# A mixture of eight experts: every token through all of them, or sorted blocks of each token's two choices

## What was changed

Layer 2 of each half (512 tokens, 1024 pairs of token and expert) is computed for the chosen experts alone. The pairs are given places in a list sorted by expert, where each expert's part is rounded up to whole blocks of 128 rows, so that 15 blocks hold any case (`SLOT_BLOCKS`). GpSimd writes the token rows to these places in DRAM by 8 indirect DMAs for each half, the sync queue reads them back, TensorE transposes them, and each block is multiplied with its own expert's weights (0.5 MB, read from DRAM for each block into one of 8 buffers, at an address that depends on the data) in fp32 without high and low parts. Each block's rows go to DRAM by an indirect DMA (30 in all) into the order of the tokens and are read back once for each half; VectorE weighs them with the gates. The routing (largest logits, ranks in each expert, bounds of the blocks) is new work in small operations on VectorE and TensorE. In layer 0 the next tile's up product is no longer issued ahead of this tile's transposes, and half 0's score products now stand behind the last block. The core of the diff:

```diff
-LAG, SLOTS = 3, 4
-WSLOTS = 16
+WSLOTS, MSLOTS = 16, 8
+TSLOTS = WSLOTS // J
+TOPK = 2
+SLOT_BLOCKS = (TOPK * HALF + E * (P - 1)) // P
+XG = 4
+GROUPS = (SLOT_BLOCKS + XG - 1) // XG
+ROWS = TOPK * HALF
+DX = D + 1
+HID, EO = 3, 8
 ...
+        xg_d = nc.dram_tensor("xg_rows", (SLOT_BLOCKS * P, DX), F32).ap()
+        y_d = [nc.dram_tensor(f"y_rows{hv}", (ROWS + SLOT_BLOCKS * P, D), F32).ap() for hv in range(2)]
 ...
-        HID_BANK, GATE_BANK, Y_BANK = (0, 1, 3), (6, 5), ((2, 4), (7, 4))
-        YTM_BANK, N3_BANK = (2, 0), (6, 1)
+        ROUTE_BANK = NT_BANK
+        HID_BANK, XG_BANK, Y_BANK = (0, 1, 3), 5, ((4, 2), (4, 7))
 ...
+            def weights(g):
+                k = g % MSLOTS
+                if g == 0 or g == SLOT_BLOCKS:
+                    sp.wait_ge(expert_ready, g // SLOT_BLOCKS + 1)
+                if g >= MSLOTS:
+                    sp.wait_ge(down_done, g - MSLOTS + 1)
+                else:
+                    sp.wait_ge(o_done, (B - WSLOTS + k) // J + 1)
+                e = sp.value_load(expert_of[0:1, g:g + 1], min_val=0, max_val=E - 1)
+                sp.dma_start(l0_w[:, k, 0:F], w1_d[:, bass.ds(e * F, F)]).then_inc(d_moe[k], 16)
+                sp.dma_start(l0_w[:, k, F:2 * F], w2_d[:, bass.ds(e * F, F)]).then_inc(d_moe[k], 16)
+            def gathered(hv):
+                sp.wait_ge(d_spread[hv], 16 * TOPK * 4)
+                if hv:
+                    sp.wait_ge(xg_turned, GROUPS)
+                    sp.wait_ge(back_ready, 1)
+                src = xg_d.rearrange("(b p) d -> p b d", p=P)
+                sp.dma_start(xg[:, 0:XG, :], src[:, 0:XG, :]).then_inc(d_xg[hv], 16)
+                sp.dma_start(xg[:, XG:SLOT_BLOCKS, :], src[:, XG:SLOT_BLOCKS, :]).then_inc(d_xg[hv], 16)
+            def returned(hv):
+                last = SLOT_BLOCKS * (hv + 1)
+                for k in range(EO):
+                    sp.wait_ge(d_yrow[k], 16 * len(range(k, last, EO)))
+                if hv:
+                    sp.wait_ge(rows_added, 1)
+                sp.dma_start(yk[:, :, :, :], y_d[hv][0:ROWS, :].rearrange("(k t p) d -> p k t d", k=TOPK, p=P))\
+                    .then_inc(d_yk[hv], 16)
+            for g in range(NBLK):
+                if g == 3:
+                    gathered(0)
+                if g == MSLOTS:
+                    sp.wait_ge(o_done, T)
+                    sp.dma_start(bias[:, :, :, :, :], fside_d).then_inc(d_bias, 16)
+                if g == SLOT_BLOCKS + 4:
+                    gathered(1)
+                if g == SLOT_BLOCKS + MSLOTS:
+                    returned(0)
+                weights(g)
+            returned(1)
             for hv in range(2):
 ...
+            def spread(hv, i):
+                if i == 0:
+                    pool.wait_ge(d_zero, 16)
+                    pool.wait_ge(place_ready, hv + 1)
+                    if hv:
+                        pool.wait_ge(d_xg[0], 32)
+                pool.wait_ge(hfx_ready, TOPK * hv + i // 4 + 1)
+                pool.indirect_dma_start(xg_d[:, :], bass.IndirectOffsetOnAxis(ap=place_u[:, i:i + 1], axis=0),
+                                        hfx[:, i // 4, i % 4, :], None).then_inc(d_spread[hv], 16)
+            def give_back(g):
+                hv, k = slot_block(g)
+                if k == 0:
+                    pool.wait_ge(back_ready, hv + 1)
+                pool.wait_ge(eo_ready, g + 1)
+                pool.indirect_dma_start(y_d[hv][:, :], bass.IndirectOffsetOnAxis(ap=back_u[:, hv, k:k + 1], axis=0),
+                                        eo[:, g % EO, :], None).then_inc(d_yrow[g % EO], 16)
+            for t in range(T):
                 row_norm(t, 0)
-                if t == T - 3:
+                if t >= T - 2:
+                    for i in range(2):
+                        spread(0, 4 * (t - T + 2) + i)
+                row_norm(t, 1)
+                if t == 4:
                     token_norm(0)
-                row_norm(t, 1)
-            w1_lo_part(0)
-            w1_lo_part(1)
+                if t >= T - 2:
+                    for i in range(2, 4):
+                        spread(0, 4 * (t - T + 2) + i)
+            token_norm(1)
 ...
+            for g in range(NBLK):
+                give_back(g)
+                if g == 4:
+                    for i in range(TOPK * 4):
+                        spread(1, i)
+                if g == 9:
+                    pool.wait_ge(o_done, T)
                     pool.memset(vb[0][:, :, :], 0.0).then_inc(v_zeroed, 1)
+                if g == 10:
                     mask_scores()
+                if g in range(11, 15):
+                    add_mask(0, g - 11)
+                if g == SLOT_BLOCKS + 4:
                     norms(0)
+                if g in range(SLOT_BLOCKS + 8, SLOT_BLOCKS + 12):
+                    add_mask(1, g - SLOT_BLOCKS - 8)
+            pool.wait_ge(up_done, NBLK)
             pool.memset(vb[1][:, :, :], 0.0).then_inc(v_zeroed, 1)
+            subtract(0, 0)
+            subtract(0, 1)
+            subtract(0, 2)
+            subtract(0, 3)
 ...
+            def rows_out(hv):
+                act.wait_ge(hf_turned, hv + 1)
+                act.wait_ge(consts_ready, 1)
+                if hv:
+                    act.wait_ge(d_spread[0], 16 * TOPK * 4)
+                for k in range(TOPK):
+                    act.activation(hfx[:, k, :, 0:D], by_tile(bank[ROUTE_BANK[hv]][:, :]), ACT.Copy).then_inc(hfx_ready, 1)
 ...
+            def gathered(hv, j):
+                n = min(XG, SLOT_BLOCKS - j * XG) * P
+                act.wait_ge(xg_turned, GROUPS * hv + j + 1)
+                if hv:
+                    act.wait_ge(up_done, min(XG * (j + 1), SLOT_BLOCKS))
+                act.activation(xg_t[:, j * XG * P:j * XG * P + n], bank[XG_BANK][:, 0:n], ACT.Copy).then_inc(xg_t_ready, 1)
+            def relu(g):
+                hv, k = slot_block(g)
+                act.wait_ge(up_done, g + 1)
+                if k == 0:
+                    act.wait_ge(b1_col_ready, hv + 1)
+                if g >= HID:
+                    act.wait_ge(down_done, g - HID + 1)
+                for c in range(C):
+                    w = slice(c * P, (c + 1) * P)
+                    act.activation(hid[:, g % HID, w], bank[HID_BANK[g % 3]][:, w], ACT.Relu,
+                                   bias=b1_col[:, hv, c, k:k + 1]).then_inc(relu_ready, 1)
+            def expert_out(g):
+                hv, k = slot_block(g)
+                act.wait_ge(down_done, g + 1)
+                if g >= EO:
+                    act.wait_ge(d_yrow[g % EO], 16 * (g // EO))
+                act.activation(eo[:, g % EO, :], bank[Y_BANK[hv][g % 2]][:, 0:D], ACT.Copy).then_inc(eo_ready, 1)
 ...
+            def ways_back(hv):
+                dve.wait_ge(d_xg[hv], 32)
+                owner = xg[:, :, D]
+                link(dve.scalar_tensor_tensor(back[:, 0, :], owner, float(ROWS * hv), spare[:, :], ALU.is_le, ALU.mult))
+                link(dve.tensor_scalar(back[:, 1, :], owner, -float(ROWS * hv + 1), 0.0, ALU.add, ALU.max))
+                dve.tensor_tensor(back_u[:, hv, :], back[:, 0, :], back[:, 1, :], ALU.add).then_inc(back_ready, 1)
 ...
+            for t in range(T):
+                residual(t)
+                if t == 4:
+                    center(0)
+                if t == 5:
+                    choose_first(0)
+                if t == 6:
+                    places(0)
+                residual_norm(t)
+                rotate(t)
+                if t == 4:
+                    token_variance(0)
+                if t == 5:
+                    choose_second(0)
+                if t == 6:
+                    experts(0)
+                rotate_norm(t)
+                if t == 4:
                     affine_rows(0)
                 if t == 5:
+                    count_blocks(0)
+            gates(0)
+            center(1)
+            ways_back(0)
+            token_variance(1)
+            affine_rows(1)
+            dve.wait_ge(d_spread[0], 16 * TOPK * 4)
+            owners = hfx[:, :, :, D].rearrange("p k t -> p (k t)")
+            dve.tensor_scalar(owners, owners, float(ROWS), None, ALU.add).then_inc(consts_ready, 1)
+            choose_first(1)
+            add_y_bias(0)
+            choose_second(1)
+            count_blocks(1)
+            places(1)
+            experts(1)
+            gates(1)
+            ways_back(1)
+            add_y_bias(1)
 ...
-                link(dve.tensor_tensor(rows, rows, by_tile(bank[YTM_BANK[hv]][:, :]), ALU.add))
+                dve.wait_ge(d_yk[hv], 16)
+                for k in range(TOPK):
+                    for i in range(4):
+                        ins = dve.scalar_tensor_tensor(rows[:, i, :], yk[:, k, i, :], gate[:, hv, k, i:i + 1], rows[:, i, :],
+                                                       ALU.mult, ALU.add)
+                    if k == 0:
+                        link(ins)
+                then(ins, rows_added, hv + 1)
 ...
+            l3_start(0)
```

(221 more changed lines are left out.)

547 lines of the change are left out of this document (204 added, 343 removed).

## The program it belongs to

```python
h_flat = h.reshape(-1, D)                                   # 1024 x 128
probs = jax.nn.softmax(h_flat @ router_w, axis=-1)          # 8 experts
gates, idx = jax.lax.top_k(probs, TOPK)                     # TOPK = 2
gates = gates / gates.sum(-1, keepdims=True)
combine = jnp.zeros((N, E), h_flat.dtype).at[jnp.arange(N)[:, None], idx].add(gates)
hid = jax.nn.relu(jnp.einsum('nd,edf->nef', h_flat, exp_w1) + exp_b1)   # F = 512
eout = jnp.einsum('nef,efd->ned', hid, exp_w2) + exp_b2
y = jnp.einsum('ned,ne->nd', eout, combine)
return x + y.reshape(x.shape)
```

## Where the time went without the edit

| | |
|---|---|
| time, median of 3 runs | 283.15 us (282.88 to 287.58) |
| time of the profiled execution | 284.23 us |
| its span | 282.5 us |
| TensorE busy | 239.2 us (85%), 1322 matmul records |
| TensorE weight loads | 142.8 us (51%) |
| VectorE, ScalarE, GpSimd busy | 142.7, 114.1, 61.6 us |
| chain that ended last | TensorE 66%, VectorE 12%, DMA and its queue 9% |
| moved by DMA | 26.98 MB, mean 96 GB/s, nearly all in the first 78 us |
| mean granted TensorE clock | 0.903 of full |

### Profiler output for the unedited kernel

The page is one execution under the profiler, slowest core; times in us unless marked ns, Lnnn a source line. Parts: engine busy times, 40 slices in busy tenths (PEclk is TensorE's granted clock), DMA queues, the critical chain, the costliest instruction groups (busy, mean ns, idle before and its releaser), DMA issues.

```text
span 282.5 us, 3949 instructions
## 1 busy us (share of the span) xinstructions
PE 239.2 (85%) x1322; PEld 142.8 (51%) x1322; DVE 142.7 (51%) x372; ACT 114.1 (40%) x199; POOL 61.6 (22%) x77
## 2 busy tenths in 40 slices
PE   0688887863898999999998899969999598939993
PEld 0653333322763555655454454646663456937572
DVE  2330556535373643764118344426574789488600
ACT  1436411140953255444543056762254024710640
POOL 1000222316317324940005100003123100221100
PEclk9999999995597799999999699999999986556999
DMA  6999899999800000000000000000000000000001
GB/s 234 354 386 329 294 342 314 347 354 399 354 16 0 2 1 1 0 0 0 2 0 0 0 0 3 0 0 0 2 1 0 2 0 2 0 0 2 0 37 41
DMA packets 11446, 26.98 MB, mean 96 GB/s; under 512 B 1402, under 2 KB 1530, under 8 KB 10914
## 3 DMA queue, kind: packets, MB, share of 16 engines
q1 hardware_dynamic: 11426, 26.73, 26.3%
HBM read 26.20 MB, written 0.52 MB: 95 GB/s over the span
## 4 chain that ended last, share of the span: by engine, by line
PE 66%; DVE 12%; issue 5%; SPq 5%; DMA 4%; ACT 4%; POOL 2%; DVEq 0%; ACTq 0%
PE bank L1069 63%; DMA l_w<-in_wi 3%; DVE nrm_tm L869 2%; DVE recip L936 2%; SPq L324 2%; SPq L326 1%; SPq L327 1%; DMA early<-in_early 1%; POOL sums L363 1%; ACT vb L548 1%; PE bank L1217 1%; DVE stat L859 1%; PE bank L1293 1%; DVE ctx_t L891 1%; DVE y_gated L851 0%
## 5 line engine op out<-in xcount | busy, mean ns | idle before, releaser
L512 ACT ACTIVATE relu_r<-bank,early 128x512 f32<-128x512 f32 x64 | 43.8, 686 | 72.8 <-PE bank L1069 72.7
L1069 PE MATMUL bank<-relu_r,w 128*128 128x512 f32 x128 | 69.8, 631 | 0.0
L1069 PE MATMUL bank<-hf_hi,w_hi 128*128 128x512 f32 x64 | 46.8, 731 | 2.0 <-issue 1.3
L1069 PEld LDWEIGHTS bank<-relu_r,w 128*128 128x128 f32 x128 | 23.8, 197 | 10.2 <-issue 6.0
L362 POOL TENSOR_SCALAR veps<-stat 128x1 f32<-128x1 f32 (+1 forms) x20 | 4.5, 224 | 108.8 <-DVE stat L706 63.0
L851 DVE TENSOR_TENSOR y_gated<-bank,gate_w 128x512 f32<-128x512 f32 x16 | 11.0, 689 | 32.7 <-ACT gate_w L524 28.3
L1069 PE MATMUL bank<-hf_lo,w_hi 128*128 128x512 f32 x64 | 27.2, 424 | 0.0
L1069 PE MATMUL bank<-hf_hi,w_lo 128*128 128x512 f32 x64 | 27.0, 421 | 0.0
L409 POOL TENSOR_TENSOR sc<-sc,smax 128x512 f32<-128x512 f32 x8 | 8.4, 1048 | 74.9 <-DVE smax L927 74.9
L1069 PEld LDWEIGHTS bank<-kx,qx 64*128 64x128 f32 x128 | 18.1, 244 | 11.3 <-issue 9.1
L1069 PE MATMUL bank<-kx,qx 64*128 64x64 f32 x128 | 19.4, 327 | 3.8 <-ACT vb L548 2.3
(11 more groups left out here) (178 smaller groups left out, 357.1 us busy)
## 6 DMA issues: line engine op xcount, KB each, us to landing
l_w<-in_wi SPq DMA_DIRECT2D x32, 256.0 KB, 4.1
l_w<-in_wo SPq DMA_DIRECT2D x32, 256.0 KB, 4.4
stage<-in_w SPq DMA_DIRECT2D x4, 512.0 KB, 10.8
w<-in_w SPq DMA_DIRECT2D x2, 1024.0 KB, 10.5
bias<-in_fside SPq DMA_DIRECT2D x1, 2048.0 KB, 10.1
late<-in_late SPq DMA_DIRECT2D x1, 1026.0 KB, 12.1
early<-in_early SPq DMA_DIRECT2D x1, 669.0 KB, 3.9
x_t<-in_x_t SPq DMA_DIRECT2D x1, 512.0 KB, 5.1
```

Of the source, the lines that this page charges most:

```text
L512: act.activation(relu_r[:, q % SLOTS, :], bank[HID_BANK[q % 3]][:, :], ACT.Relu, bias=col("exp_b1", e * C + c)).then_inc(relu_ready, 1)
L1069: return pe.matmul(out, lhsT, rhs, start=start, stop=stop)
```

## Measured

The edit cost 1.8% of the run time.

The changed kernel takes 286.97 us (median of 4 runs, 285.80 to 287.08), the kernel before 283.52 us beside it; the ratio is 1.018, with a 95% interval of 1.012 to 1.024. It is 1.8% slower, where 238 us had been predicted. Executions of one kernel fall into faster and slower ones some per cent apart: every ratio and its interval compare the faster ones alone, while the medians take all (their quotient here is 1.012).

The account below looks back on a forecast made before the run. TensorE was taken to bound the kernel behind the first stage. Savings of 54 us against 21 us added gave minus 33, and some 12 us of old gate and accumulate work gone made 283 - 45 = 238 us, range 220 to 262.

Parts of the forecast that it names:

- about 3 us later: Before the first expert block: half 0's spread, read back and transpose, and a first stage without look-ahead, add about 3 us.
- 46 indirect transfers: On GpSimd, priced by no row: at an estimated 1.3 us each they take 60 us, which fits beside TensorE.
- 10 us for half 0's scores behind the experts: After the experts: half 0's scores, with DVE bound softmax work, add 10 us, partly against half 1's row return.
- 3 us for half 1's return: After the experts: the row return of half 1 adds 3 us on the path.
- stall of 5 us: In the expert stretch: waiting until half 0's rows have gone out, come back and been normalised adds 5 us.
- 0.26 us for a 128-column product: Expert blocks on TensorE: one product costs 0.26 us against 1.09 us for 512 columns; 240 take 61 us.
- DMA hidden beside TensorE: Expert stretch: weights of 30 x 0.5 MB take 45 us, hidden behind 64 us of TensorE, eight slots ahead.
- 1.3 us for an indirect transfer: On GpSimd: estimated from a 128x512 operation on that engine, 60 us for all 46.
- Its fear that they would take 3.5 us: GpSimd's indirect transfers would take 160 us and pace the expert stretch, 300 us in all; chance of slower 0.05.
- The gain in the middle: First to last expert product: terms of -36, -18, -12 and +5 us, together -61 us.
- 18 us for dips and waits: Old expert stretch: its clock dips and waits shrink in part, minus 18 us.
- 12 us for gate work: Old expert stretch: some 12 us of gate and accumulate work that ordered TensorE is gone.

## Afterwards

### Why the prediction was wrong

The kernel had been predicted at 238 us, 45 us less than 283; it took 286.97 us, a ratio of 1.018 (1.012 to 1.024).

- **The main cause.** The stretch from the first to the last expert product got shorter by 55.9 us (145.3 to 89.4 us), and the two stretches outside it gave 57.4 us back: the first expert product starts 35.1 us later (108.2 us, before 73.0), and the last one is followed by 86.4 us, before 64.2. The larger part is the late start. Between half 0's normalised rows and the first block the change puts choice, ranks, places, eight indirect spreads, read back and transposes, among the last tiles of layer 0: 40.2 us, where the kernel before needed 2.7 us. With that way left out for half 0 (its blocks then compute other pairs) the start moved to 94.4 us and the ratio fell to 0.984 (0.971 to 0.997); with layer 0's look-ahead (the next tile's up product issued ahead) put back as well, to 86.5 us and 0.950 (0.935 to 0.965). So 13.8 of the 35.1 us are shown to be the way into the blocks, and 21.7 us that way and the look-ahead together. The other 13.5 us stay open; the rows show layer 0 still ending later and transposes of norms and gates, with 7.6 us of waits, ahead of the first block.
- **The step that failed.** The prediction put the spread, the read back, the transposes and the lost look-ahead together at "about 3 us later": it measured 35. Its 46 indirect transfers were priced as work that fits beside TensorE, not as a wait ahead of the first block. In the trace GpSimd issues half 0's eight spreads between the norms of tiles 6 and 7, two at a time, from 83.2 to 99.7 us, each pair behind a norm, where eight in a row take 10 us (1.26 us from start to start). Then come the landing of the last one (2.3 us after its issue began), 4.8 us of read back and 1.8 us of transposes and a copy. The serial order through five engines (TensorE, VectorE, ScalarE, GpSimd and the sync queue) set the start, and none of the rows of the kernel before that the prediction used could show it.
- **The slow pace of layer 0.** The prediction didn't see that the 32 down records would take 1.93 us in each of the eight tiles; in the kernel before they took 1.08 us in seven. With products that nobody reads in the gaps they took 1.08 us in all eight tiles, and the first block started at 102.2 us; with the look-ahead back they did so in five of eight tiles, and it started at 103.2 us. Each moves the start by 5 to 6 us by itself (with the mask work later and the score products added, the look-ahead moved it by 1.8 us only), and the look-ahead by a further 7.9 us, 94.4 to 86.5, once the routing is out of the way. The Trainium skill's page "TensorE: Matmul & The Clock Gate", section "Part 1: The HAM clock gate", says that the default state is throttled and that activity releases it. The traces agree so far as the records have two paces a factor of 1.8 apart and filled gaps bring the fast one.
- **The tail.** The prediction put 10 us for half 0's scores behind the experts and 3 us for half 1's return; the last stretch grew by 22.3 us, of which the scores and their softmax are 25.6 us (27.7 us between the last expert product and the sums, before 2.1). Four pairs of score parts take 4.53 us each, and TensorE then waits 7.7 us, 4.0 us of it behind half 1's work in VectorE's order. The slow pace is part of it: 16 records that took 3.59 us also ran in 1.97, and then pairs came 3.0 us apart. But with products that nobody reads in the gaps the phase took 27.6 and 27.9 us, since these products cost what they gave. No run put the scores back between the blocks, so what their exposure costs is read from the rows alone.
- **Half 0's return.** The prediction's stall of 5 us until half 0's rows are out, back and normalised was about right: 4.4 us of waiting, and a slow stretch behind it. GpSimd's order is the cause: 8.4 us of its work on the mask stood ahead of the last way back. With the mask work behind all of them, and half 0's norm two blocks earlier, the ratio was 0.986 (0.976 to 0.996).
- **What was right, and what was luck.** The prediction took 0.26 us for a 128-column product (0.22 measured), DMA hidden beside TensorE (no expert product waited for its weights), and 1.3 us for an indirect transfer as an estimate (1.26 us from one start to the next measured, 0.98 us of it GpSimd's busy time). Its fear that they would take 3.5 us did not come about. The gain in the middle came near, -61 us against -55.9, but partly by luck: its terms of 18 us for dips and waits and 12 us for gate work rest on no row and no run checks them, the 240 products took 54 us (30 blocks of 1.79 us) where 61 had been counted, and half 1's own way into its blocks, which left TensorE waiting 3.2 us at 147.4 us, is missing from the sum. A spread costs latency besides: 2.29 us from the start of the last one's issue to its landing. The Trainium skill's page "DMA: Bandwidth & Descriptors", section "Anatomy of one DMA", gives 2.0 us and the bytes at 436 GB/s for this path, which is 2.15 us for 128 rows of 516 bytes as an estimate; the trace agrees.

### What to carry to other kernels

Before counting saved work, mark the first and the last instruction of the stage and ask what the change puts between its input and its first instruction. Data-dependent placement through DRAM is a serial chain: the eight transfers were cheap as work, and dear as something that the first product waits for. Where other work could hide such a chain it belongs ahead of the stage; no run here tried that. In a program of in-order engines, a short job placed between the links of a chain delays it by its own waits, as the norms did between the spreads and the mask work between the ways back. A stage that was interleaved with the old one becomes exposed when the old one shrinks, and has to be priced alone.

### What the runs showed of the hardware

- Layer 0 without look-ahead has two paces for nearly one order of work: in the changed kernel 8.2 to 8.3 us a tile (tiles 2 to 5, 32 down records in 1.93 us), in the kernel before without its look-ahead 5.0 us a tile from 34 us on (1.08 us), each with two idle gaps of 0.6 to 0.7 us in a tile. What decides between them was not found.
- The column of the granted clock can miss the slow pace. The same stretch of the changed kernel and of the one with products between the scores, whose layer 0 is the same; from 38 us on the down records take 1.93 us in both:

```profile
30.00:60.00 30.00, 25.79 (x184) 11.34 (x184) 12.95 (x48) 4.64 (x8) 6.32 (x16) 1.00 1.02 366
```

```profile
30.00:60.00 30.00, 25.12 (x184) 11.06 (x183) 13.68 (x50) 4.84 (x8) 6.33 (x16) 0.51 1.03 375
```

The column says 1.00 for one and 0.51 for the other. From 40 to 60 us it says 0.50 in the second, the level of 1.2 GHz, and 1.00, the level of 2.4 GHz, in two kernels whose down records take 1.08 us there (the changed kernel with products in layer 0's gaps, and the kernel before without look-ahead). So the 1.93 us go with the lower level, and the durations of the records are the surer reading. The Trainium skill's page "TensorE: Matmul & The Clock Gate", section "Part 1: The HAM clock gate", warns that these trace events were seen to be unreliable; this pair shows it.
